# Layer 1 in blocks: where the units of a batch stand between the quads of a recommendation kernel

## The chip, the cores and the metric

The kernel runs on all 8 cores of one Trainium2 chip. Each core takes 64 of the 512 rows and writes its 64 results; the cores exchange nothing. The metric is the device time of the slowest core in microseconds, as the median of several executions. One further execution was profiled; all rows shown here come from it.

## What is computed

64 embedding tables are looked up (one row of 16 numbers for each of 64 fields), a compressed interaction network of three layers runs on the 64 embeddings, and a small tower of three dense layers turns its sums and 16 dense features into one number for each row.

```python
def _L0_rec_ref(input, W0, b0, W1, b1, W2, b2):        # input: batch, 64 fields, 16
    x_vec = input
    outs = []
    for W, b in [(W0, b0), (W1, b1), (W2, b2)]:
        z = jnp.einsum('bhd,bfd->bhfd', x_vec, input)   # products of all pairs
        B, h, f, d = z.shape
        z = z.reshape(B, h * f, d)
        x_vec = jnp.einsum('oc,bcd->bod', W, z) + b[None, :, None]
        outs.append(x_vec.sum(axis=2))
    return jnp.concatenate(outs, axis=1)                # batch, 3 * 128
z = _L0_rec_ref(e, W0, b0, W1, b1, W2, b2)              # e: the looked-up embeddings
h = jnp.concatenate([z, dense_ctx], axis=1)
h = jnp.maximum(h @ W_top1 + b_top1, 0.0)
h = jnp.maximum(h @ W_top2 + b_top2, 0.0)
y = h @ W_top3
```

## The kernel before

A core has 64 rows of 16 embedding places, so 1024 columns, cut into 8 tiles of 128 (8 rows each). Its engines run programs of their own that meet at semaphores: TensorE (PE) does the matmuls, VectorE (DVE) and ScalarE (ACT) take the results out of PSUM, GpSimd (POOL) gathers the embeddings and adds, SyncE (SP) issues most loads.

**Layer 2** is the bulk of the work. A tile has 16 quads (`layer2_quad`, L734). A quad is three matmuls of 128x512 into one of five PSUM banks (L744, L745, L748): the output of layer 1, split into a high and a low part (`x1_hi`, `x1_lo`), times a piece of the weights, split in the same way. `OWNERS` (L63) says who takes a quad out of its bank: "D" is DVE, which multiplies it by the transposed embeddings `x0t` and adds it up (`sum_quad`, L465, four instructions), "A" is ACT, which multiplies and leaves the sum to POOL (`scale_quad`, L581). Before quad n, PE waits until quad n-5 is taken (`wait_taken`, L726).

**Layer 1** goes by batches of tiles, `BATCHES` (L44): the first four of one tile, then two of two tiles. Batch g is needed by the quads of its own tiles, and its layer 1 is done during the quads of an earlier tile. A batch has four units. For unit m, DVE forms products of pairs of fields (`form(g, m)`, L423: a line of 128x512, or 128x1024 for a batch of two tiles; L435 reads one operand from PSUM for batches 0 to 2, L445 both from SBUF later) into one of four slots of `z`. PE then runs `layer1_unit(g, m)` (L708), four fp32 matmuls (eight instructions in the trace) into the bank `acc` (L718), after waiting until the form is done (L716). The last unit also adds the squares (L723), formed by ACT (`square`, L552). After it ACT takes `x1_hi` (L569) and DVE takes `x1_lo` and a sum (L454).

Three other things stand between quads on PE. `select_shifts` and `select_pairs` (L664, L677) lay out batches 1 and 2 from the gathered embeddings. `turn_x0(g)` (L687) transposes the embeddings of a batch; for batch 1 and 2 it waits until all four forms of that batch are done (L693), since it overwrites their operand; from batch 3 on it goes through `acc`, and then the first unit waits until ACT has copied it out (L715). `gram_of(T)` (L750) starts layer 3 of a finished tile.

**What sets the order.** Tables written by hand say ahead of which quad (tile, quad) each piece stands: `UNIT_AT` (L79) the units on PE, `FORM_AT` (L84) the forms on DVE, `TURN_AT` (L89) the turning on PE and its copy on ACT, `GRAM_AT` (L92) layer 3, `SPLIT_AT` and `ROUND_AT` the splitting of the layer-2 weights, of which each piece of two quads waits for its own. `X1_AT` (L101) and `SQUARE_AT` (L102) follow from `UNIT_AT`: the taking of `x1` stands where the last unit stands, the square two quads earlier. Every engine goes through the same sequence of tiles and quads and does at each place what its tables say, in order; the loop on PE is at L802 to L814, that on DVE at L500 to L513, that on ACT at L619 to L636. So DVE reaches `form(1, 3)`, which stands at (0, 9), after it has summed quad (0, 7), and `form(2, 3)`, at (1, 10), after it has summed (1, 9).

In the text (T, q) is the place ahead of quad q of tile T, and "L748 of (T, q)" is the third matmul of that quad.

Of the kernel before, what the change touches and what calls it, by code (L numbers as in the profile page):

```python
# [29 lines left out]
TILES = ROWS // P  # L30
# [9 lines left out]
UNITS, UNIT = 4, 4  # L40
# [35 lines left out]

ROUND_AT = {(0, 3): 4, (0, 6): 5, (0, 8): 6, (0, 10): 7}
SPLIT_AT = {(0, 2): 3, (0, 6): 5, (0, 11): 7}
UNIT_AT = {(0, 8): (1, 0), (0, 9): (1, 1), (0, 10): (1, 2), (0, 12): (1, 3),  # L79
# [4 lines left out]
FORM_AT = {(0, 4): (1, 0), (0, 5): (1, 1), (0, 6): (1, 2), (0, 9): (1, 3),  # L84
# [4 lines left out]
TURN_AT = {(0, 13): 1, (1, 12): 2, (2, 6): 3, (3, 4): 4, (5, 0): 5}  # L89
SHIFTS_AT, PAIRS_AT = {(0, 1): 1, (1, 1): 2}, {(0, 3): 1, (1, 3): 2}  # L90
BLOCKS_AT = {0: (0, 1), 1: (2,), 2: (3,), 3: (4,), 5: (5,)}
GRAM_AT = {(2, 4): 0, (3, 4): 1, (4, 0): 2} | {(T + 1, 13): T for T in range(3, TILES - 2)}  # L92


def earlier(places, quads):

    return {divmod(T * QUADS + q - quads, QUADS): what for (T, q), what in places.items()}

X1_AT = {at: unit[0] for at, unit in UNIT_AT.items() if unit[1] == UNITS - 1}  # L101
SQUARE_AT = {at: unit[0] for at, unit in earlier(UNIT_AT, 2).items() if unit[1] == 2}  # L102
TAKE_GRAM_AT = earlier(GRAM_AT, -1)


# [15 lines left out]
def build(nc, ids, tables, dense, w0a, w0b, w0sq, w1, w2, bias, bias1, wt1, wt1d, bt1, wt2, bt2, wt3, sel, mask, fold, out):  # L121
    x0_scratch = nc.dram_tensor("x0_scratch", (SEL_W, ROWS), F32, kind="Internal").ap()

    with ExitStack() as ctx:
# [265 lines left out]
        def _(dve):  # L390
# [26 lines left out]
            def split_w1(k):  # L417
                cols = slice(k * PIECE_COLS, (k + 1) * PIECE_COLS)
                dve.wait_ge(w1_rounded, k + 1)
                dve.tensor_tensor(w1_lo[:, cols], w1_whole[:, cols], w1_hi[:, cols].bitcast(F32),  # L420
                                  ALU.subtract).then_inc(w1_split[k], 1)
# [32 lines left out]
            def take_x1_lo(g):  # L454

                first, end = BATCHES[g]
                cols, width = slice(first * P, end * P), (end - first) * P
                dve.wait_ge(x1_hi_ready, g + 1)
                dve.scalar_tensor_tensor(x1_lo[:, cols], acc[:, 0:width], bias_sb[:, 0:1], x1_hi[:, cols].bitcast(F32),  # L459
                                         ALU.add, ALU.subtract).then_inc(x1_lo_ready, 1)  # L460
                dve.tensor_reduce(sum1_bare[:, first * TILE_B:end * TILE_B],
                                  acc[:, 0:width].rearrange("p (b d) -> p b d", d=EMBED),
                                  AX.X, ALU.add).then_inc(sum1_taken, 1)
# [36 lines left out]
            for T in range(TILES):  # L500

                dve.wait_ge(x0t_ready, batch_of(T) + 1)
                for q in range(QUADS):
# [4 lines left out]
                    if (T, q) in SPLIT_AT:  # L508
                        split_w1(SPLIT_AT[T, q])
                    if (T, q) in X1_AT:  # L510
                        take_x1_lo(X1_AT[T, q])
                    if OWNERS[T][q] == "D":
# [33 lines left out]
        def _(act):  # L546
            def round_w1(k):
                cols = slice(k * PIECE_COLS, (k + 1) * PIECE_COLS)
                act.wait_ge(w1_in[k], 16)
                act.activation(w1_hi[:, cols], w1_whole[:, cols], ACT.Copy).then_inc(w1_rounded, 1)  # L550

            def square(g):  # L552

                first, end = BATCHES[g]
                width = (end - first) * P
                if g < SELECTED:
                    act.wait_ge(xs_copied, HALVES * (g + 1))
                else:
                    act.wait_ge(x0_loaded[g], 48)
                if g > 0:  # L560
                    act.wait_ge(layer1_done, g)
                act.activation(z_sq[:, 0:width], xs[:, 0, first * P:end * P], ACT.Square).then_inc(squared, 1)

            def copy_shifts(g):

                act.wait_ge(xs_selected, g + 1)
                act.activation(xs[:, :, g * P:g * P + half], xs_ps[g][0], ACT.Copy).then_inc(xs_copied, 1)
# [7 lines left out]
            def take_x0t(g):  # L575
                first, end = BATCHES[g]
                act.wait_ge(x0t_done, g + 1)
                act.activation(x0t[:, first:end, :].rearrange("p t f -> p (t f)"),
                               turned_ps[g][:, 0:(end - first) * FIELDS], ACT.Copy).then_inc(x0t_ready, 1)
# [39 lines left out]
            for T in range(TILES):  # L619

                act.wait_ge(x0t_ready, batch_of(T) + 1)
                for q in range(QUADS):
                    if (T, q) in SHIFTS_AT:
                        copy_shifts(SHIFTS_AT[T, q])
                    if (T, q) in TURN_AT:
                        take_x0t(TURN_AT[T, q])
                    if (T, q) in ROUND_AT:
                        round_w1(ROUND_AT[T, q])
                    if (T, q) in SQUARE_AT:
                        square(SQUARE_AT[T, q])  # L630
                    if (T, q) in X1_AT:
                        take_x1_hi(X1_AT[T, q])
                    if (T, q) in TAKE_GRAM_AT:
# [22 lines left out]
        def _(pe):  # L656
# [51 lines left out]
            def layer1_unit(g, m):  # L708
                n = g * UNITS + m
                width = (BATCHES[g][1] - BATCHES[g][0]) * P  # L710
                if g > 0 and m == 0:

                    pe.wait_ge(sum1_taken, g)
                    if turned_ps[g] is acc:
                        pe.wait_ge(x0t_ready, g + 1)  # L715
                pe.wait_ge(formed, n + 1)  # L716
                for k in range(UNIT):
                    mm = pe.matmul(acc[:, 0:width], w0_sb[:, m * UNIT + k, :], z[:, n % Z_SLOTS, k, 0:width],  # L718
                                   start=m == 0 and k == 0, stop=False)
                mm.then_inc(unit_used, 1)  # L720
                if m == UNITS - 1:
                    pe.wait_ge(squared, g + 1)
                    pe.matmul(acc[:, 0:width], w0sq_sb[:, :], z_sq[:, 0:width],  # L723
                              start=False, stop=True).then_inc(layer1_done, 1)
# [9 lines left out]
            def layer2_quad(T, q):  # L734
                cols = slice(T * P, (T + 1) * P)
                n = T * QUADS + q
                bank, w = y[n % Y_BANKS], slice(q * QUAD_COLS, (q + 1) * QUAD_COLS)
                if n >= Y_BANKS:
                    wait_taken(n - Y_BANKS)
                if q == 0:  # L740
                    pe.wait_ge(x1_hi_ready, batch_of(T) + 1)
                if T == 0 and q % PIECE_QUADS == 0:
                    pe.wait_ge(w1_split[q // PIECE_QUADS], 1)
                pe.matmul(bank[:, :], x1_hi[:, cols], w1_hi[:, w], start=True, stop=False)  # L744
                pe.matmul(bank[:, :], x1_hi[:, cols], w1_lo[:, w], start=False, stop=False)  # L745
                if q == 0:
                    pe.wait_ge(x1_lo_ready, batch_of(T) + 1)
                pe.matmul(bank[:, :], x1_lo[:, cols], w1_hi[:, w], start=False, stop=True).then_inc(y_done, 1)  # L748

            def gram_of(T):  # L750

                pe.wait_ge(x2t_ready, T + 1)

                pe.wait_ge(blocks_ready, 2 + batch_of(T))

                pe.wait_ge(x0t_ready, len([bank for bank in turned_ps if bank is not acc]))
                if T > 0:
                    pe.wait_ge(gram_ready, ROW_GROUPS * T)
                for r in range(ROW_GROUPS):
                    group = slice(r * GROUP_ROWS, (r + 1) * GROUP_ROWS)  # L760
                    mm = pe.matmul(gram_ps[r][:, 0:GROUP_B * GRAM_F], x2t[group, T % 2, :],  # L761
                                   blocks[group, T].rearrange("p b f -> p (b f)"), start=True, stop=True)
                mm.then_inc(gram_done, 1)
# [38 lines left out]
            for T in range(TILES):  # L802
                for q in range(QUADS):
                    if (T, q) in SHIFTS_AT:
                        select_shifts(SHIFTS_AT[T, q])
                    if (T, q) in PAIRS_AT:
                        select_pairs(PAIRS_AT[T, q])
                    if (T, q) in TURN_AT:
                        turn_x0(TURN_AT[T, q])
                    if (T, q) in UNIT_AT:  # L810
                        layer1_unit(*UNIT_AT[T, q])
                    if (T, q) in GRAM_AT:
                        gram_of(GRAM_AT[T, q])
                    layer2_quad(T, q)  # L814

            gram_of(TILES - 2)
# [111 lines left out]
```

## Time and profile before

| what | us |
|---|---|
| median of 3 runs (lowest to highest) | 181.76 (180.76 to 181.92) |
| the profiled execution's own time | 177.56 |
| its span, slowest core (core 7) | 175.7 |
| spans of the 8 cores | 169.8 to 175.7 |
| PE busy on core 7 | 165.5 (94%) |
| DVE, ACT, POOL busy on core 7 | 125.1, 86.4, 129.1 |

The span runs from the first to the last instruction of the slowest core; the execution's own time has 1.9 us around it. A row of a timeline has the start in the span, the duration, the engine, the line and the operation, with "xN" where N neighbours are merged and, in brackets, the idle time of the engine ahead of it and what ended that. Matmuls overlap: one of 128x512 is listed with some 0.40 us, while the next starts 0.23 us after it, so distances are taken from start to start.

### The profile page before, as it was taken

The page shows a single profiled execution, that of the slowest core. Times are in us where ns is not written, and L with a number is a line of the kernel's source. Part 1 is how long each engine was busy: PE and PEld are TensorE (multiplying, and loading weights), DVE is VectorE, ACT ScalarE, POOL GpSimd, SP SyncE. Part 2 cuts the span into 40 slices and gives each one's busy share as a digit, 9 for nine tenths or more (in the row PEclk, how much of TensorE's full clock was granted, in tenths as well). Part 3 has the DMA queues.
Part 4 walks back from the last instruction along what each step waited for, and adds up shares of the span by engine and source line. Part 5 has one row for each costly group of instructions (what it writes and reads, how often), then busy time and mean ns, then how long its engine had stood idle before and what let it go on. Part 6 is the DMA issues. An engine that isn't in the chain of part 4 may idle for free.

```text
span 175.7 us, 3190 instructions; the slowest of 8 cores (169.8 to 175.7 us)
## 1 busy us (share of the span) xinstructions
PE 165.5 (94%) x1058; PEld 130.6 (74%) x1058; DVE 125.1 (71%) x360; ACT 86.4 (49%) x267; POOL 129.1 (73%) x114
## 2 busy tenths in 40 slices
PE   0798959999999999999999999999999999999995
PEld 0355647888778886888788778688877868878994
DVE  1137666389669879999998497599857967897111
ACT  2010545297535338454833568664255877752211
POOL 0866544809999999999999899999966986994000
PEclk9999975699899999999999999899999989999999
DMA  4767997015000002366001378930008860000000
GB/s 93 209 144 252 312 274 236 2 26 119 7 4 4 4 0 50 33 108 111 3 7 45 90 87 138 264 144 6 0 0 287 231 265 0 4 2 2 4 4 0
DMA packets 9314, 15.68 MB, mean 89 GB/s; under 512 B 2498, under 2 KB 7234, under 8 KB 9042
## 3 DMA queue, kind: packets, MB, share of 16 engines
q1 hardware_dynamic: 7698, 15.09, 32.3%
q0 software_dynamic: 1024, 0.26, 1.9%
q10 hardware_dynamic: 576, 0.13, 0.4%
q8 instruction: 8, 0.13, 0.3%
q14 instruction: 8, 0.07, 0.1%
HBM read 14.99 MB, written 0.49 MB: 88 GB/s over the span
## 4 chain that ended last, share of the span: by engine, by line
PE 85%; DMA 12%; issue 1%; POOL 1%; DVE 0%; ACT 0%
PE y L744 19%; PE y L748 17%; PE y L745 17%; PE acc L718 14%; DMA emb<-in_tables,rows 8%; PE gram_ps L661 3%; PE gram_ps L761 3%; DMA w_sb<-in_w0a 3%; PE y L776 2%; PE acc L776 2%; DMA ids_info<-in_ids 1%; PE gram_ps L850 1%; PE acc L723 1%; PE acc L704 1%; PE y L829 1%
## 5 line engine op out<-in xcount | busy, mean ns | idle before, releaser
L483 DVE SCALAR_TENSOR_TENSOR acc_v<-y,x0t,acc_v 128x128 f32<-128x128 f32 x264 | 73.1, 342 | 17.9 <-PE y L748 17.3
L593 ACT ACTIVATE prod<-y,x0t 128x128 f32<-128x128 f32 x216 | 61.9, 370 | 44.4 <-PE y L748 40.1
L744 PE MATMUL y<-w_hi,x_hi 128*128 128x512 f32 x128 | 56.3, 440 | 0.0
L364 POOL TENSOR_TENSOR acc_p<-acc_p,prod 128x512 f32<-128x512 f32 x38 | 50.6, 1331 | 6.9 <-ACT prod L593 3.6
L748 PE MATMUL y<-w_hi,x_lo 128*128 128x512 f32 x128 | 52.1, 407 | 0.5 <-DVE x_lo L459 0.5
L745 PE MATMUL y<-w_lo,x_hi 128*128 128x512 f32 x128 | 51.9, 406 | 0.0
L311 POOL DMA_INDIRECT emb<-in_tables,rows x32 | 35.6, 1111 | 15.9 <-DMA w_whole<-in_w 5.3
L718 PE MATMUL acc<-z,w_sb 128*128 128x128 f32 (+1 forms) x192 | 31.9, 311 | 0.7 <-DVE z L435 0.6
L718 PEld LDWEIGHTS acc<-z,w_sb 128*128 128x128 f32 x192 | 28.3, 191 | 5.3 <-issue 1.5
L744 PEld LDWEIGHTS y<-w_hi,x_hi 128*128 128x128 f32 x128 | 25.2, 197 | 8.0 <-issue 1.5
L748 PEld LDWEIGHTS y<-w_hi,x_lo 128*128 128x128 f32 x128 | 25.1, 196 | 6.7 <-DVE x_lo L459 1.0
L745 PEld LDWEIGHTS y<-w_lo,x_hi 128*128 128x128 f32 x128 | 25.3, 198 | 4.5
L445 DVE TENSOR_TENSOR z<-pair,xs 128x1024 f32<-128x1024 f32 (+1 forms) x12 | 19.9, 1659 | 0.0
L767 PE MATMUL y<-sel_sb 128*128 128x512 f32 (+1 forms) x14 | 9.1, 779 | 5.3 <-DMA sel_sb<-in_sel 5.3
L550 ACT ACTIVATE w_hi<-w_whole 128x1024 fp32r<-128x1024 f32 x8 | 8.6, 1077 | 7.0 <-DMA w_whole<-in_w 7.0
L601 ACT ACTIVATE gram<-gram_ps 128x260 f32<-128x260 f32 x15 | 8.6, 681 | 6.7 <-PE gram_ps L761 6.7
L364 POOL TENSOR_TENSOR acc_p<-prod 128x512 f32<-128x512 f32 x8 | 11.1, 1392 | 0.5
L375 POOL TENSOR_TENSOR acc_p<-acc_p,acc_v 128x512 f32<-128x512 f32 x7 | 9.9, 1408 | 0.6 <-DVE acc_v L483 0.5
L767 PEld LDWEIGHTS y<-sel_sb 128*128 128x128 f32 x14 | 3.3, 259 | 8.4 <-DMA sel_sb<-in_sel 5.3
L420 DVE TENSOR_TENSOR w_lo<-w_whole,w_hi 128x1024 fp32r<-128x1024 f32 x6 | 7.5, 1243 | 2.9 <-ACT w_hi L550 2.9
L319 POOL TENSOR_TENSOR w_lo<-w_whole,w_hi 128x1024 fp32r<-128x1024 f32 x2 | 4.8, 2378 | 5.5 <-ACT w_hi L550 5.5
L481 DVE TENSOR_SCALAR acc_v<-y,x0t 128x128 f32<-128x128 f32 x24 | 6.9, 341 | 0.0
(81 smaller groups left out, 115.1 us busy)
## 6 DMA issues: line engine op xcount, KB each, us to landing
w_whole<-in_w SPq DMA_DIRECT2D x8, 512.0 KB, 9.2
w_early<-in_w SPq DMA_DIRECT2D x1, 2048.0 KB, 20.6
z<-in_w SPq DMA_DIRECT2D x1, 2048.0 KB, 10.5
w_sb<-in_w0a SPq DMA_DIRECT2D x2, 512.0 KB, 4.9
gram<-in_w0b SPq DMA_DIRECT2D x2, 512.0 KB, 6.3
xs<-x_scratch SPq DMA_DIRECT2D x2, 512.0 KB, 9.2
pair<-x_scratch SPq DMA_DIRECT2D x4, 256.0 KB, 12.0
xs<-in_wt SPq DMA_DIRECT2D x1, 768.0 KB, 12.1
```

Of the source, the lines that this page charges most:

```text
L311: pool.indirect_dma_start(out=emb[:, n * EMBED:(n + 1) * EMBED], out_offset=None, in_=tables, in_offset=bass.IndirectOffsetOnAxis(ap=rows[ ...
L364: pool.tensor_tensor(acc_p[:], sum_of, prod[:, (first + a) % PRODS], ALU.add).then_inc(added, 1)
L375: pool.tensor_tensor(acc_p[:], acc_p[:], acc_v[:, par], ALU.add).then_inc(added, 1)
L445: dve.tensor_tensor(z[:, n % Z_SLOTS, :, 0:width], operand.rearrange("p (k n) -> p k n", k=1).to_broadcast([P, UNIT, width]), xs[:, :, col ...
L483: op = dve.scalar_tensor_tensor(acc_v[:, par, k, :], y_f, x0t[:, T, f:f + 1], bias1_rows[:, :] if first else acc_v[:, par, k, :], ALU.mult ...
L550: act.activation(w1_hi[:, cols], w1_whole[:, cols], ACT.Copy).then_inc(w1_rounded, 1)
L593: op = act.activation(prod[:, mine % PRODS, k, :], y[n % Y_BANKS][:, k * HID:(k + 1) * HID], ACT.Copy, scale=x0t[:, T, f:f + 1])
L718: mm = pe.matmul(acc[:, 0:width], w0_sb[:, m * UNIT + k, :], z[:, n % Z_SLOTS, k, 0:width], start=m == 0 and k == 0, stop=False)
L744: pe.matmul(bank[:, :], x1_hi[:, cols], w1_hi[:, w], start=True, stop=False)
L745: pe.matmul(bank[:, :], x1_hi[:, cols], w1_lo[:, w], start=False, stop=False)
L748: pe.matmul(bank[:, :], x1_lo[:, cols], w1_hi[:, w], start=False, stop=True).then_inc(y_done, 1)
L767: pe.matmul(fill_ps[:, 0:times * P], sel_sb[:, 0:P], sel_sb[:, 0:P].rearrange("p (r n) -> p r n", r=1).to_broadcast([P, times, P]), start= ...
```

## The change

All of it is in the tables and in the order of one loop. For batches 1 to 3 all four units, the squares and (for batches 1 and 2) the turning stand at one place: (0, 11), (1, 12) and (2, 12). For batches 4 and 5 the units stand in pairs, at (3, 7) and (3, 12), and at (5, 5) and (5, 13). The turning of batch 3 goes from (2, 6) to (2, 5), where the first `gram_of` comes too, that of batch 5 from (5, 0) to (5, 1). At one place PE now does turning, gram, units. `FORM_AT`, the places of the forms on DVE, stays as it is.

```diff
-UNIT_AT = {(0, 8): (1, 0), (0, 9): (1, 1), (0, 10): (1, 2), (0, 12): (1, 3),
-           (1, 7): (2, 0), (1, 9): (2, 1), (1, 11): (2, 2), (1, 13): (2, 3),
-           (2, 7): (3, 0), (2, 9): (3, 1), (2, 11): (3, 2), (2, 13): (3, 3),
-           (3, 6): (4, 0), (3, 8): (4, 1), (3, 10): (4, 2), (3, 12): (4, 3),
-           (5, 4): (5, 0), (5, 6): (5, 1), (5, 8): (5, 2), (5, 11): (5, 3)}
+UNITS_AT = {(0, 11): (1, (0, 1, 2, 3)), (1, 12): (2, (0, 1, 2, 3)), (2, 12): (3, (0, 1, 2, 3)),
+            (3, 7): (4, (0, 1)), (3, 12): (4, (2, 3)), (5, 5): (5, (0, 1)), (5, 13): (5, (2, 3))}
 FORM_AT = {(0, 4): (1, 0), (0, 5): (1, 1), (0, 6): (1, 2), (0, 9): (1, 3),
            (1, 4): (2, 0), (1, 6): (2, 1), (1, 8): (2, 2), (1, 10): (2, 3),
            (2, 4): (3, 0), (2, 6): (3, 1), (2, 8): (3, 2), (2, 10): (3, 3),
            (3, 3): (4, 0), (3, 5): (4, 1), (3, 7): (4, 2), (3, 9): (4, 3),
            (4, 15): (5, 0), (5, 1): (5, 1), (5, 3): (5, 2), (5, 6): (5, 3)}
-TURN_AT = {(0, 13): 1, (1, 12): 2, (2, 6): 3, (3, 4): 4, (5, 0): 5}
+TURN_AT = {(0, 11): 1, (1, 12): 2, (2, 5): 3, (3, 4): 4, (5, 1): 5}
-GRAM_AT = {(2, 4): 0, (3, 4): 1, (4, 0): 2} | {(T + 1, 13): T for T in range(3, TILES - 2)}
+GRAM_AT = {(2, 5): 0, (3, 4): 1, (4, 0): 2} | {(T + 1, 13): T for T in range(3, TILES - 2)}
...
-X1_AT = {at: unit[0] for at, unit in UNIT_AT.items() if unit[1] == UNITS - 1}
-SQUARE_AT = {at: unit[0] for at, unit in earlier(UNIT_AT, 2).items() if unit[1] == 2}
+X1_AT = {at: g for at, (g, units) in UNITS_AT.items() if UNITS - 1 in units}
+SQUARE_AT = {at: g for at, (g, units) in earlier(UNITS_AT, 2).items() if UNITS - 1 in units}
...
                     if (T, q) in TURN_AT:
                         turn_x0(TURN_AT[T, q])
-                    if (T, q) in UNIT_AT:
-                        layer1_unit(*UNIT_AT[T, q])
                     if (T, q) in GRAM_AT:
                         gram_of(GRAM_AT[T, q])
+                    if (T, q) in UNITS_AT:
+                        g, units = UNITS_AT[T, q]
+                        for m in units:
+                            layer1_unit(g, m)
                     layer2_quad(T, q)
```

## Rows read from the trace of the kernel before

**Rows 1.** The page, core 7: busy time, share of the span, instructions, by engine

```profile
PE 165.5 (94%) x1058; PEld 130.6 (74%) x1058; DVE 125.1 (71%) x360; ACT 86.4 (49%) x267; POOL 129.1 (73%) x114
```

**Rows 2.** PE's waits, core 7: who, for whom, us in total, times, longest

```profile
PE acc L718 <- DVE z L435: 0.6, 2, 0.3
```

**Rows 3.** Timeline of PE, tile 1: quads, a unit, the turning

```profile
57.66 0.39 PE L748 MATMUL y<-w_hi,x_lo 128*128 128x512 f32 x1
...
58.35 0.39 PE L748 MATMUL y<-w_hi,x_lo 128*128 128x512 f32 x1
58.58 1.05 PE L718 MATMUL acc<-z,w_sb 128*128 128x128 f32 x8
...
59.93 0.40 PE L748 MATMUL y<-w_hi,x_lo 128*128 128x512 f32 x1
...
61.19 0.40 PE L748 MATMUL y<-w_hi,x_lo 128*128 128x512 f32 x1
```

**Rows 4.** Timeline of PE, tiles 0 to 4: third matmuls of quads, one unit

```profile
35.96 0.40 PE L748 MATMUL y<-w_hi,x_lo 128*128 128x512 f32 x1
...
51.64 0.39 PE L748 MATMUL y<-w_hi,x_lo 128*128 128x512 f32 x1
...
63.71 0.39 PE L748 MATMUL y<-w_hi,x_lo 128*128 128x512 f32 x1
...
70.67 0.40 PE L748 MATMUL y<-w_hi,x_lo 128*128 128x512 f32 x1
71.21 1.13 PE L718 MATMUL acc<-z,w_sb 128*128 128x128 f32 x8
...
83.89 0.40 PE L748 MATMUL y<-w_hi,x_lo 128*128 128x512 f32 x1
...
85.85 0.40 PE L748 MATMUL y<-w_hi,x_lo 128*128 128x512 f32 x1
...
113.30 0.43 PE L748 MATMUL y<-w_hi,x_lo 128*128 128x512 f32 x1
```

In order these are (0, 7), (1, 3), (1, 14), (2, 6) with the first unit of batch 3 behind it, (3, 3), (3, 4) and (4, 14). Turning and gram stand between (3, 3) and (3, 4).

**Rows 5.** Timeline of DVE, tiles 0 and 1: forms, and the sum of (1, 3)

```profile
39.30 0.68 DVE L435 TENSOR_TENSOR z<-gram_ps,xs 128x512 f32<-128x512 f32 x1
...
52.07 1.13 DVE L483 SCALAR_TENSOR_TENSOR acc_v<-y,x0t,acc_v 128x128 f32<-128x128 f32 x4 [0.80 <-PE y L748]
...
59.13 0.68 DVE L435 TENSOR_TENSOR z<-gram_ps,xs 128x512 f32<-128x512 f32 x1
```

The first is form(1, 3), the last form(2, 3).

**Rows 6.** Timeline of DVE: sums from (1, 14), sum of (2, 2), form(3, 3)

```profile
64.14 2.16 DVE L483 SCALAR_TENSOR_TENSOR acc_v<-y,x0t,acc_v 128x128 f32<-128x128 f32 x8 [0.45 <-PE y L748]
...
67.25 1.12 DVE L483 SCALAR_TENSOR_TENSOR acc_v<-y,x0t,acc_v 128x128 f32<-128x128 f32 x4
...
75.55 2.28 DVE L445 TENSOR_TENSOR z<-pair,xs 128x512 f32<-128x512 f32 x1
```

**Rows 7.** The same on core 0: sum of (2, 2), form(3, 3)

```profile
62.43 1.12 DVE L483 SCALAR_TENSOR_TENSOR acc_v<-y,x0t,acc_v 128x128 f32<-128x128 f32 x4
...
70.53 0.67 DVE L445 TENSOR_TENSOR z<-pair,xs 128x512 f32<-128x512 f32 x1
```

**Rows 8.** Timeline of DVE: forms (4, 0), (4, 1), (5, 0), (5, 1)

```profile
84.98 1.31 DVE L445 TENSOR_TENSOR z<-pair,xs 128x1024 f32<-128x1024 f32 x1
...
87.33 2.18 DVE L445 TENSOR_TENSOR z<-pair,xs 128x1024 f32<-128x1024 f32 x1
...
114.81 2.05 DVE L445 TENSOR_TENSOR z<-pair,xs 128x1024 f32<-128x1024 f32 x1
...
118.86 1.66 DVE L445 TENSOR_TENSOR z<-pair,xs 128x1024 f32<-128x1024 f32 x1
```

**Rows 9.** Timelines of PE, cores 1 and 4: batch 0's last two units

```profile
19.01 3.65 PE L718 MATMUL acc<-z,w_sb 128*128 128x128 f32 x16 [1.97 <-DVE z L435]
...
19.06 2.02 PE L718 MATMUL acc<-z,w_sb 128*128 128x128 f32 x16 [1.69 <-DVE z L435]
```

**Rows 10.** Core 1, PE by stretches: us, PE busy (x), granted clock, DMA share, GB/s

```profile
19.06:22.47 3.41, 3.41 (x16) 0.50 0.94 255
```

## The prediction

> **What bounds the kernel now.** I read the busy times first: PE is at work for 94% of the span [rows 1], so the end is set by what PE has to do and by how long it stands. Then PE's waits: of all that it waits for after the start, the forms cost it 0.6 us in two places [rows 2]. Batches 1 to 5 thus come out of DVE just in time or early, unit by unit. Then the timeline of PE around a unit, for what the breaks in the run of quads cost; and last DVE's timeline, for when each form is done, which is what decides here.
>
> **What a unit costs.** From L748 to L748, a quad with nothing ahead of it takes 58.35 - 57.66 = 0.69, over many quads 0.70. With a unit ahead it is 59.93 - 58.35 = 1.58, so the unit adds 0.89, or 0.11 for each of its 8 instructions [rows 3]. A run of 16 without any quad is listed with 2.02 on core 4 [rows 9], a unit of 8 with 1.05 [rows 3], so 8 more in a run take 0.97, 0.12 each. Breaking up the quads costs nothing, so putting the units together saves nothing by itself. The turning alone, two instructions, costs 61.19 - 59.93 - 0.70 = 0.56 [rows 3]; beside other work it could cost as little as 2 x 0.11 = 0.22, a gain of 0 to 0.34 in tiles 0 and 1. I take 0, as the array has to be switched from 64 rows back to 128 in either place.
>
> **What the change adds: PE waits for the last form of a batch.** Today PE fills the time in which DVE forms with the units already formed. Afterwards it goes through the quads ahead of the block at 0.70 each and then stands at the turning or the block until the last form is done (the turning of batch 1 and 2 waits for all four as well). DVE keeps its order, and none of its forms waits for a unit of the same batch, so a form comes at the same distance behind the quad that DVE waits for. For each block I compare the two distances, on core 7.
>
> Tile 0: L748 of (0, 7) starts at 35.96 [rows 4]. Three quads and 0.23 later PE is at (0, 11): 35.96 + 2.10 + 0.23 = 38.3. form(1, 3) ends at 39.30 + 0.68 = 39.98 [rows 5]. Stall 1.7 (with the turning cheaper, net 1.4).
>
> Tile 1: DVE waits for quad (1, 3) today, 0.80 us [rows 5], and from there on has no gap up to form(2, 3), which ends at 59.81, 8.17 after L748 of (1, 3) at 51.64 [rows 4]. PE needs 8 x 0.70 + 0.23 = 5.83 to (1, 12). Stall 2.3 (net 2.0 to 2.4).
>
> Tile 2: after the block of tile 1 the quads (1, 12) to (1, 14) come at once, and DVE is again at (1, 14) as that quad arrives. From L748 of (1, 14), 63.71 [rows 4], over the sum at 64.14 and that of (2, 2), ended 68.37, to form(3, 3), ended 77.83 [rows 6], it is 14.1. PE needs 13 x 0.70 + 0.23 plus turning and gram at (2, 5). Together they cost 85.85 - 83.89 - 0.70 = 1.26 at (3, 4), with two instructions more [rows 4], so 1.05; in all 10.4. Stall 3.7. But DVE's four forms of this batch, 0.67 to 2.28 each [rows 6, 7], depend on what GpSimd does just then: from the end of the sum of (2, 2) to the end of form(3, 3) core 7 takes 9.5, core 0 71.20 - 63.55 = 7.65 [rows 7], and with all four at 0.68 it would be 4 x 0.68 + 3 x 1.12 less 0.6 of overlap = 5.5. So the stall is 3.7, 1.9 or none; I take 2.2, near core 0. Two things come back: the first unit after the turning starts 71.21 - 70.67 = 0.54 after L748 in place of 0.23 and its first instruction is slow by 0.07, as it waits for ACT's copy of `acc` [rows 4]; this 0.38 goes. And turning and gram at one place save one switch, between 0 and the 0.56 that the turning costs alone; I take 0.3. Net 1.5 (from -0.9 to 3.3).
>
> The forms with one operand in PSUM (L435) took 0.68 in both tiles [rows 5]; those with both in SBUF (L445) took 0.67 to 2.28 [rows 6, 7]. The Trainium skill, "SBUF — State Buffer", section "Who interferes with whom", has it that a VectorE instruction with two SBUF inputs and a GpSimd one that reads SBUF block each other, and that the later one waits for the whole of the earlier. The rows agree. By the rule all four forms could meet an addition, each then at 2.28: 5.5 + 4 x 1.6 = 11.9 for the stretch, a stall of 6.1 and a sum of 13.3 (an estimate) where the rows give 9.4.
>
> Tile 3, first pair: PE is at (3, 7) 8 quads and 1.26 + 0.23 after L748 of (2, 14): 7.1. DVE reaches the end of the sum of (3, 2) as in tile 2, 0.43 + 4.23 = 4.7 after it [rows 6], and form(4, 1) ends 89.51 - 84.98 = 4.5 after the start of form(4, 0) [rows 8], so at 9.1. Stall 2.0; with forms of 1.31 only 1.1, with two of 2.2 it is 2.9. Second pair: DVE gets quad (3, 8) only after the first pair, needs 0.43 + 1.12 + 1.31 = 2.8 from its L748 to the end of form(4, 3), and PE needs 3 x 0.70 + 0.23 = 2.3 to (3, 12). Stall 0.45, with a form of 2.18 1.3.
>
> Tile 5: form(5, 1) ends at 120.52 [rows 8], 7.2 after L748 of (4, 14) at 113.30 [rows 4]. PE needs 6 x 0.70 + 0.23 and the turning, 0.56 + 2 x 0.11, in all 5.2. Stall 2.0, with forms of 1.31 only 0.9; I take 1.4. At (5, 13) the forms are long done, and three quads (2.1) stand between the block and (6, 0), as today in tile 1 without a wait.
>
> Sum of the stalls: 1.7 + 2.3 + 1.5 + 2.0 + 0.45 + 1.4 = 9.4; with all lower ends 4.9, with all upper ends 13.6.
>
> **What lies behind these waits.** On PE everything is in order, so each stall delays all that follows; nothing on PE is idle later to pay it back [rows 1, 2]. Behind DVE's wait for `x1_hi` at the block stand only sums of quads that PE makes after the block; behind ACT's, the same. During a block (four units and squares, 34 x 0.11 = 3.8) DVE empties its banks and then idles; that costs nothing by itself, but it is why DVE does not get ahead of the next batch's forms. GpSimd gets its inputs later and has more room. SP's loads for the end start with the last squares, about two quads later, with 30 us to go.
>
> **The clock.** A stall also lets TensorE's clock fall. On core 1 PE stood 1.97 us, and the granted clock was then 0.50 (1.2 GHz) for 3.41 us; the 16 instructions took 3.65, against 2.02 on core 4 after 1.69 us of idle time [rows 9, 10]. A fall costs 1.6. Of my stalls, those of tiles 1, 2 and 3 are about 2 or above. I count two falls, 3.2; none to four: 0 to 6.5.
>
> **The sum.** 9.4 + 3.2 = 12.6 on the profiled execution: 177.56 to 190.2. The median of the runs shown is 4.2 above it; the added waits don't depend on what makes that up, so I add them to the median: 181.76 + 12.6 = 194.4, own range 192 to 197.5.
>
> **Rivals.**
> (a) The stalls come, the clock holds. For it: 1.69 us of idle time left it up [rows 9]. 181.76 + 9.4 = 191.1. Chance 0.25.
> (b) Core 7's forms in tile 2 (3.7 in place of 2.2) and four falls: 9.4 + 1.5 + 6.5 = 17.4, so 199.1. Chance 0.14.
> (c) Later stalls shrink: with PE late, GpSimd is through its gathers, forms are short, and only tiles 0, 1 and 3 count, at low ends: 1.4 + 2.0 - 0.9 + 1.1 = 3.6, so 185.4. Against it: GpSimd has additions all the same. Chance 0.09.
> (d) Faster: the forms are in time, and what is left is the 0.38 at (2, 7), the merged turnings (0.3 + 2 x 0.34) and no stall: 181.76 - 1.4 = 180.4. It decides at (1, 12): form(2, 3) must end within 5.8 of L748 of (1, 3). Today it takes 8.17, of which five sums and four forms are each at their shortest; nothing in the diff shortens them. Chance 0.07, of which a part would only reach no change.
>
> **How the numbers follow.** The forecast has 0.45, (a) 0.25, (b) 0.14, (c) 0.09, (d) 0.07. The range 187.5 to 199 holds the forecast, nearly all of (a) and over half of (b). A measurement of this kernel tells about 1% from no change. Faster by over 1% gets 0.04 and within 1% 0.03, both from (d), slower 0.93.
>
> **What would show it.** In the profile after: PE idle ahead of L704 at (0, 11) and (1, 12), 1.5 to 2.4 us each, released by DVE's L435; ahead of L718 at (2, 12) and (3, 7), released by L445; a granted clock of 0.50 behind one or more of them; L718's distance still 0.11. It is wrong if PE shows no such idle time, if form(2, 3) ends at another distance than 8.2 from L748 of (1, 3), or if the units take less than 0.11 an instruction.

## The result, and the profile after

The changed kernel is slower: 184.08 us median of 10 runs (181.65 to 185.01), against 180.46 (177.33 to 183.43) for the kernel before; the ratio, by which it is judged here, is 1.0306 [1.0216, 1.0397]. The ratios leave out runs that were slowed by a lower clock on some cores, so 1.0306 is not the quotient of the two medians, e5 to e8 below have none, and of e6 to e9 the table takes the cores that were not slowed. On 180.46 the ratio is 5.5 us, on the forecast's 181.76 it would be 187.3. The forecast was 12.6 us more, 194.4 against 181.76, with a range from 187.5: the direction is right, the size is not. The profiled execution took 183.19 us, with a span of 181.4 on core 6.

The page, core 6, answers to [rows 1]. PE has as much to do as before, 165.5 us, in a longer span, so all that was added is time in which PE stands or runs slower:

```profile
PE 165.5 (91%) x1058; PEld 130.6 (72%) x1058; DVE 121.9 (67%) x360; ACT 85.8 (47%) x267; POOL 128.8 (71%) x114
```

PE's waits, core 6 (who, for whom, us in total, times, longest), answer to [rows 2]. Lines are three lower than before: L715 is the unit, L701 the turning, L741, L742 and L745 the quad, L432 and L442 the forms.

```profile
PE gram_ps L701 <- issue: 2.2, 1, 2.2
...
PE acc L715 <- DVE z L432: 1.6, 2, 1.3
...
PE y L741 <- DVE w_lo L417: 0.7, 1, 0.7
PE gram_ps L701 <- DVE z L432: 0.7, 1, 0.7
```

L715's 1.6 belong to batch 0, before any quad. New are 2.2 and 0.7 at the turning and 0.7 for a piece of the layer-2 weights (`w_lo`); no wait for L442, the forms of batches 3 to 5, stands in the list of this core. Timelines of PE and then of DVE, core 6, tile 0:

```profile
38.16 0.39 PE L745 MATMUL y<-w_hi,x_lo 128*128 128x512 f32 x1
...
39.56 0.40 PE L745 MATMUL y<-w_hi,x_lo 128*128 128x512 f32 x1
40.68 0.47 PE L741 MATMUL y<-w_hi,x_hi 128*128 128x512 f32 x1 [0.73 <-DVE w_lo L417]
...
42.32 0.40 PE L701 MATMUL gram_ps<-sel_sb,xs 64*128 64x64 f32 x2 [0.70 <-DVE z L432]
42.65 5.47 PE L715 MATMUL acc<-z,w_sb 128*128 128x128 f32 x32
```

```profile
39.31 1.23 DVE L417 TENSOR_TENSOR w_lo<-w_whole,w_hi 128x1024 fp32r<-128x1024 f32 x1 [0.67 <-ACT w_hi L547]
40.45 1.12 DVE L480 SCALAR_TENSOR_TENSOR acc_v<-y,x0t,acc_v 128x128 f32<-128x128 f32 x4
41.49 0.68 DVE L432 TENSOR_TENSOR z<-gram_ps,xs 128x512 f32<-128x512 f32 x1
```

The first row is L745 of (0, 7). With no units to do at (0, 8) to (0, 10), PE first catches up with the splitting of the weights for quad (0, 10) and then with form(1, 3). `OWNERS` gives quad (0, 7) to ACT, so what DVE does ahead of form(1, 3) is that splitting and the sum of (0, 6), the row between them. The turning starts 0.15 after that form. Tile 1, the same two views:

```profile
56.70 0.39 PE L745 MATMUL y<-w_hi,x_lo 128*128 128x512 f32 x1
...
62.27 0.39 PE L745 MATMUL y<-w_hi,x_lo 128*128 128x512 f32 x1
64.89 0.40 PE L701 MATMUL gram_ps<-sel_sb,xs 64*128 64x64 f32 x2 [2.22 <-issue]
65.22 3.84 PE L715 MATMUL acc<-z,w_sb 128*128 128x128 f32 x32
68.89 0.39 PE L720 MATMUL acc<-z_sq,w0sq_sb 128*128 128x128 f32 x2
```

```profile
57.13 1.13 DVE L480 SCALAR_TENSOR_TENSOR acc_v<-y,x0t,acc_v 128x128 f32<-128x128 f32 x4 [0.80 <-PE y L745]
...
64.11 0.68 DVE L432 TENSOR_TENSOR z<-gram_ps,xs 128x512 f32<-128x512 f32 x1
```

From quad (1, 3), at 56.70, DVE has no gap up to form(2, 3), which ends at 64.79. PE was through with its quads at 62.27 and stood 2.22 us. The releaser is given as "issue", but the turning starts 0.10 after the form, which ended last. The 32 instructions of the block have the same pitch as a unit alone, 0.11. Tiles 2, 3 and 5, PE and then DVE:

```profile
81.17 0.40 PE L745 MATMUL y<-w_hi,x_lo 128*128 128x512 f32 x1
81.40 3.73 PE L715 MATMUL acc<-z,w_sb 128*128 128x128 f32 x32
...
94.14 3.62 PE L715 MATMUL acc<-z,w_sb 128*128 128x256 f32 x16
...
101.09 3.62 PE L715 MATMUL acc<-z,w_sb 128*128 128x256 f32 x16
...
124.89 3.71 PE L715 MATMUL acc<-z,w_sb 128*128 128x256 f32 x16
```

```profile
77.19 2.31 DVE L442 TENSOR_TENSOR z<-pair,xs 128x512 f32<-128x512 f32 x1
...
82.16 0.73 DVE L442 TENSOR_TENSOR z<-pair,xs 128x512 f32<-128x512 f32 x1
```

Nothing here stands in brackets: block and pairs begin 0.23 after the last quad. The block at (2, 12) begins at 81.40 while its last form ends only at 82.89. One place is not so on every core. In the pair at (3, 7) the second unit waits for its form on core 7:

```profile
85.47 1.89 PE L715 MATMUL acc<-z,w_sb 128*128 128x256 f32 x8
88.06 1.99 PE L715 MATMUL acc<-z,w_sb 128*128 128x256 f32 x8 [0.70 <-DVE z L442]
```

On cores 0 and 3 the second unit begins 0.49 after the instruction ahead of it in place of 0.22, and the pair takes 0.37 longer; on the other five there is no such break. Last, core 2 by stretches (us, PE busy, granted clock, DMA share, GB/s):

```profile
58.30:60.60 2.30, 0.07 (x2) 1.00 0.05 4
61.79:65.20 3.41, 3.41 (x18) 0.50 0.00 0
65.20:70.00 4.80, 4.80 (x29) 1.00 0.31 30
```

Behind the idle stretch in tile 1 the granted clock fell to 0.50 (1.2 GHz) for 3.41 us, as on cores 1, 4 and 5; on core 6 it had fallen in tile 0, where the block took 5.47 in place of 3.84, and it held in tile 1.

For the experiments PE's way is cut at third matmuls of quads. Each number is a core's distance between the two, less (1 - granted clock) times the length of each slowed stretch in it, and of that the median over the cores. (0, 15) to (1, 3) is 5.23 to 5.26 in every kernel, (6, 0) to (7, 15) 22.5 wherever the clock held. In tile 3, the column "to (3,15)", cores of one kernel differ: before, five have 19.7 and three 20.3 to 20.8.

| kernel | (0,7) to (0,15) | (1,3) to (1,15) | to (2,15) | to (3,15) | to (5,3) | to (6,0) |
|---|---|---|---|---|---|---|
| before | 9.93 | 12.76 | 16.69 | 19.73 | 16.38 | 17.22 |
| after | 11.65 | 14.93 | 16.07 | 19.78 | 16.43 | 17.34 |
| e1 | 10.91 | 12.70 | 16.84 | 19.78 | 16.44 | 17.24 |
| e2 | 9.93 | 14.96 | 16.02 | 20.75 | 16.44 | 17.24 |
| e3 | 9.93 | 12.76 | 16.00 | 21.19 | 16.44 | 17.54 |
| e4 | 11.65 | 14.89 | 17.79 | 22.92 | 16.41 | 19.14 |
| e6 | 11.65 | 13.18 | 16.02 | 19.78 | 16.44 | 17.24 |
| e7 | 9.92 | 12.76 | 16.00 | 20.6 | 16.10 | 17.23 |
| e8 | 9.93 | 12.70 | 17.48 | 19.78 | 16.43 | 17.24 |
| e9 | 9.93 | 12.75 | 15.95 | 20.67 | 16.06 | 17.25 |

After less before: +1.72 in tile 0, +2.17 in tile 1, -0.62 in tile 2, and 0.22 in all that follows, so +3.5. In tile 3 the three cores whose clock held in tiles 0 and 1 (0, 3 and 7) take 20.15, 20.14 and 20.73, the others 19.8 or less. What is left of the 5.5, 2.0, is put down to the clock, which e10 and e11 test.

### The profile page after: what moved, and what is told of

Same layout as the page of the kernel before. It is cut to its first block, busy times and chain, and to the rows that moved or that the text cites. A ratio compares the mean times of both kernels' runs of the same rounds, so it can differ in the third digit from the quotient of the medians.

```text
span 181.4 us, 3190 instructions; the slowest of 8 cores (173.2 to 181.4 us)
## 1 busy us (share of the span) xinstructions
PE 165.5 (91%) x1058; PEld 130.6 (72%) x1058; DVE 121.9 (67%) x360; ACT 85.8 (47%) x267; POOL 128.8 (71%) x114
## 4 chain that ended last, share of the span: by engine, by line
PE 80%; DMA 12%; issue 2%; DVE 2%; ACT 2%; SPq 0%; DVEq 0%
PE y L741 17%; PE y L745 16%; PE y L742 16%; PE acc L715 15%; DMA emb<-in_tables,rows 4%; DMA w_whole<-in_w 4%; PE gram_ps L658 3%; PE gram_ps L758 3%; DMA w_sb<-in_w0a 2%; PE y L773 2%; PE acc L773 2%; DMA ids_info<-in_ids 1%; ACT w_hi L547 1%; PE gram_ps L849 1%; PE acc L720 1%
## 5 line engine op out<-in xcount | busy, mean ns | idle before, releaser
L741 PE MATMUL y<-w_hi,x_hi 128*128 128x512 f32 x128 | 54.1, 422 | 2.6 <-ACT x_hi L569 1.9
L745 PE MATMUL y<-w_hi,x_lo 128*128 128x512 f32 x128 | 51.8, 404 | 0.5 <-DVE x_lo L456 0.5
L742 PE MATMUL y<-w_lo,x_hi 128*128 128x512 f32 x128 | 51.4, 402 | 0.0
L308 POOL DMA_INDIRECT emb<-in_tables,rows x32 | 34.6, 1082 | 18.6 <-DMA w_whole<-in_w 4.9
L715 PE MATMUL acc<-z,w_sb 128*128 128x128 f32 (+1 forms) x192 | 31.7, 325 | 1.6 <-DVE z L432 1.6
L741 PEld LDWEIGHTS y<-w_hi,x_hi 128*128 128x128 f32 x128 | 24.7, 193 | 11.4 <-ACT x_hi L569 2.7
L715 PEld LDWEIGHTS acc<-z,w_sb 128*128 128x128 f32 x192 | 28.3, 203 | 5.3 <-DVE w_sb L412 2.1
L745 PEld LDWEIGHTS y<-w_hi,x_lo 128*128 128x128 f32 x128 | 24.7, 193 | 6.9 <-DVE x_lo L456 1.0
L742 PEld LDWEIGHTS y<-w_lo,x_hi 128*128 128x128 f32 x128 | 24.8, 194 | 5.1
L442 DVE TENSOR_TENSOR z<-pair,xs 128x1024 f32<-128x1024 f32 (+1 forms) x12 | 17.1, 1424 | 0.0
L456 DVE SCALAR_TENSOR_TENSOR x_lo<-acc,bias_sb,x_hi 128x128 fp32r<-128x128 f32 (+1 forms) x6 | 2.4, 394 | 16.5 <-ACT x_hi L569 16.5
L372 POOL TENSOR_TENSOR acc_p<-acc_p,acc_v 128x512 f32<-128x512 f32 x7 | 9.0, 1286 | 2.6 <-DVE acc_v L480 2.6
L417 DVE TENSOR_TENSOR w_lo<-w_whole,w_hi 128x1024 fp32r<-128x1024 f32 x6 | 7.4, 1239 | 4.9 <-ACT w_hi L547 4.8
L569 ACT ACTIVATE x_hi<-acc,bias_sb 128x128 fp32r<-128x128 f32 (+1 forms) x6 | 2.4, 400 | 17.3 <-PE acc L720 17.3
```

The costliest lines, as they stand in the source:

```text
L308: pool.indirect_dma_start(out=emb[:, n * EMBED:(n + 1) * EMBED], out_offset=None, in_=tables, in_offset=bass.IndirectOffsetOnAxis(ap=rows[ ...
L372: pool.tensor_tensor(acc_p[:], acc_p[:], acc_v[:, par], ALU.add).then_inc(added, 1)
L442: dve.tensor_tensor(z[:, n % Z_SLOTS, :, 0:width], operand.rearrange("p (k n) -> p k n", k=1).to_broadcast([P, UNIT, width]), xs[:, :, col ...
```

## The experiments

**The theory:** the cost lies in tiles 0 and 1 alone, where the turning stands at the head of the block and waits for all four forms, and in the clock that falls behind that wait. At the later places each unit waits for its own form, so the first units cover the last form. **Rivals:** the later places cost too, hidden in another form; or the clock has no part in it, and the waits are all.

**e1, the turning behind the units.**

```diff
-                    if (T, q) in TURN_AT:
+                    if (T, q) in TURN_AT and (T, q) not in UNITS_AT:
                         turn_x0(TURN_AT[T, q])
...
                         for m in units:
                             layer1_unit(g, m)
+                        if (T, q) in TURN_AT:
+                            turn_x0(TURN_AT[T, q])
```

> The changed kernel, but at (0, 11) and (1, 12) the turning stands behind the four units. Theory A: what the change costs is the turning ahead of the units, which waits for all four forms, 1.4 us in tile 0 and 2.4 us in tile 1, and the clock that falls behind it. With the units first, unit m waits for its own form alone, and the last form has 3 x 0.89 us more. So PE has no idle time over 0.3 us at either place, and the ratio to the kernel before is 0.996 (0.985 to 1.005), as the wait of 0.38 us at (2, 7) and one switch of 0.35 us are gone. Rival B: it is the blocks that cost, as VectorE and ScalarE run dry during 3.8 us of layer 1: then the ratio stays at 1.02 to 1.03.

Measured: 178.34 against 176.91, ratio 1.0072 [1.0028, 1.0116]. PE's timeline in tile 1, core 0:

```profile
55.65 0.39 PE L745 MATMUL y<-w_hi,x_lo 128*128 128x512 f32 x1
55.88 3.73 PE L715 MATMUL acc<-z,w_sb 128*128 128x128 f32 x32
59.45 0.39 PE L720 MATMUL acc<-z_sq,w0sq_sb 128*128 128x128 f32 x2
59.76 0.43 PE L701 MATMUL gram_ps<-sel_sb,xs 64*128 64x64 f32 x2
```

The 2.2 us are gone: the block begins 0.23 behind the quad, at 55.88, where form(2, 3) on DVE begins only at 57.48. Tile 1 is back at 12.70. So it was the place of the turning, not the grouping, that cost there. But e1 isn't at 0.996: in tile 0 a wait of 0.74 for the splitting (L417) at (0, 10) stays, and tile 2 takes 0.8 more than in the changed kernel. On core 0 that is 0.34 ahead of quad (2, 11) and 0.47 in the block, where the fourth unit waits 0.20 for its form. Ahead of (2, 11) cores 4 and 5 list a wait, 0.18 and 0.90, for a bank that DVE hasn't emptied.

**e2, tile 0 as before** (single units at (0, 8), (0, 9), (0, 10), (0, 12), turning at (0, 13)).

```diff
-UNITS_AT = {(0, 11): (1, (0, 1, 2, 3)), ...
+UNITS_AT = {(0, 8): (1, (0,)), (0, 9): (1, (1,)), (0, 10): (1, (2,)), (0, 12): (1, (3,)), ...
-TURN_AT = {(0, 11): 1, ...
+TURN_AT = {(0, 13): 1, ...
```

> The changed kernel with batch 1 (units, squares, turning in tile 0) where it was before. Theory A: the 1.4 us in tile 0 go, the 2.4 us in tile 1 and a fall of the clock behind them on some cores stay: ratio 1.008 to 1.017 to the kernel before. Rival B (blocks as such): one block of three fewer, 1.02.

Measured: ratio 1.0179 [1.0128, 1.0229]. Tile 0 is back at 9.93, tile 1 keeps its 14.96. Tile 3 takes 1.0 more than before in the median: 21.4 on four cores, where PE waits 1.16 inside the pair at (3, 7).

**e3, tiles 0 and 1 as before** (e2, and batch 2 singly at (1, 7), (1, 9), (1, 11), (1, 13)).

```diff
+            (1, 7): (2, (0,)), (1, 9): (2, (1,)), (1, 11): (2, (2,)), (1, 13): (2, (3,)),
```

> The changed kernel with batches 1 and 2 where they were before, so that what is left is the block at (2, 12), the pairs in tiles 3 and 5 and the turning at (2, 5). Theory A: no stall over 0.7 us is left, ratio 0.996 (0.985 to 1.005). The prediction as it stands on record has 5.4 us of stalls in these places (tile 2: 1.5 net, tile 3: 2.5, tile 5: 1.4), ratio 1.03. Rival B: ratio 1.01 to 1.02.

Measured: ratio 1.0126 [1.0072, 1.0180], not below 1. Both tiles are as before, and the gain of 0.7 in tile 2 is there; but tile 3 takes 1.5 more than before. PE's timeline, core 2, at the pair of (3, 7) (lines two higher than in the changed kernel), where six of the seven other cores show 0.75 to 1.16 in brackets:

```profile
87.79 1.89 PE L717 MATMUL acc<-z,w_sb 128*128 128x256 f32 x8
90.82 1.99 PE L717 MATMUL acc<-z,w_sb 128*128 128x256 f32 x8 [1.14 <-DVE z L444]
```

So the theory was too simple: the pair at (3, 7) does cost, between its units, as soon as PE comes to it earlier. In the changed kernel the delay of tiles 0 and 1 pays for most of it: 0.4 is left on cores 0 and 3, 1.0 on core 7 and nothing on the five whose clock had fallen. The same holds in e10 and e11: each of the 16 cores has the break of 0.37 in this pair where its clock had held in tiles 0 and 1, and none where it had fallen.

**e4, the wait that the prediction had in mind:** the first unit of a block or pair waits for the last form of it.

```diff
-            def layer1_unit(g, m):
+            def layer1_unit(g, m, last=None):
...
-                pe.wait_ge(formed, n + 1)
+                pe.wait_ge(formed, g * UNITS + (m if last is None else last) + 1)
...
-                            layer1_unit(g, m)
+                            layer1_unit(g, m, units[-1])
```

> The changed kernel, but the first unit of every block or pair waits until the last form of that block or pair is done. That is what the prediction took for granted. If that was its only wrong step, the waits it named turn up here: ahead of the first unit at (2, 12) about 1.5 us (DVE's chain came out at 11.9 us behind L748 of (1, 14), PE's way at 10.4), at (3, 7) 1 to 2.9, at (3, 12) 0.45 to 1.3, at (5, 5) 0.9 to 2.0, and the time rises by 4 to 7 us over the changed kernel, with falls of the clock, to a ratio of 1.05 to 1.07. If there was another wrong step (forms ready earlier than worked out), the ratio stays near the changed kernel's 1.03.

Measured: 187.9, ratio 1.0568 [1.0510, 1.0627]. PE's timeline, core 6, at (2, 12), (3, 7), (3, 12) and (5, 5):

```profile
79.87 3.81 PE L715 MATMUL acc<-z,w_sb 128*128 128x128 f32 x32 [1.77 <-DVE z L442]
...
94.07 3.69 PE L715 MATMUL acc<-z,w_sb 128*128 128x256 f32 x16 [1.23 <-DVE z L442]
...
101.78 3.72 PE L715 MATMUL acc<-z,w_sb 128*128 128x256 f32 x16 [0.53 <-DVE z L442]
...
127.49 3.69 PE L715 MATMUL acc<-z,w_sb 128*128 128x256 f32 x16 [1.64 <-DVE z L442]
```

These are 5.2 us where the prediction had 2.2 + 2.0 + 0.45 + 1.4 = 6.05, place by place within 0.8; the other seven cores have some 1.46, 1.75, 0.90 and 1.64, in all 5.75. With the other wait, its stalls would have come; in the kernel as it is, PE doesn't stand ahead of the block or the pairs. The falls of the clock that were expected behind these waits didn't come: it fell behind none of the four on any core.

**e5 and e10, work in the wait.** Fp32 matmuls of the selection matrix, 2.31 us, go into `acc` ahead of the turning at (1, 12); the first unit overwrites them. e10 is e5 again, beside e11, the changed kernel again, on one chip.

```diff
+            def fill_acc(g):
+                pe.wait_ge(sum1_taken, g)
+                for times in (QUAD, QUAD, 2):
+                    pe.matmul(acc[:, 0:times * P], sel_sb[:, 0:P], ...
...
+                    if (T, q) == (1, 12):
+                        fill_acc(2)
                     if (T, q) in TURN_AT:
```

> The changed kernel with three idle fp32 matmuls (10 x 128 columns, some 2.1 us) ahead of the turning at (1, 12), into the bank acc, which the units overwrite; the wait for form(2, 3) stays as long. Theory: the fall of the granted clock to 0.50 behind the wait in tile 1 (four of eight cores in the profile of the changed kernel, 1.63 us each) comes from PE's idle time there. Then no core shows 0.50 in the stretch of the block, tile 1 takes as long as without a fall (14.9 to 15.0 us from L748 of (1, 3) to that of (1, 15)), and the ratio is 1.015 to 1.028 against the changed kernel's 1.031. Rival: the fall has another cause (then cores still fall), or the slowest core is one that had not fallen (then the time stays).

> The same kernel as in the first run with filling matmuls ahead of the turning at (1, 12), now beside the changed kernel in the same job. Theory: no core falls to 0.50 in tile 1, tile 1 takes 15.0 us on every core, and the time is 0.5 to 1.6 us under that of the changed kernel in this job. Rival: the slowest core is one whose clock would have held; then the two are within 0.5 us.

> The changed kernel, for the run with filling matmuls to be held against in the same job. Expected: ratio 1.025 to 1.04 to the kernel before; some cores with a granted clock of 0.50 in tile 1 (16.6 us there), the others 14.97.

Measured: e5 184.93 us, without a ratio, and no core at 0.50 in tile 1. e10 179.75 us, ratio 1.0177 [1.0120, 1.0234]; e11 182.51, ratio 1.0342 [1.0263, 1.0421]. PE on core 2 of e10, and on core 2 of e11:

```profile
62.29 2.31 PE L771 MATMUL acc<-sel_sb 128*128 128x512 f32 x6
64.68 0.40 PE L701 MATMUL gram_ps<-sel_sb,xs 64*128 64x64 f32 x2
65.01 3.84 PE L715 MATMUL acc<-z,w_sb 128*128 128x128 f32 x32
```

```profile
60.94 0.40 PE L701 MATMUL gram_ps<-sel_sb,xs 64*128 64x64 f32 x2 [2.22 <-issue]
61.27 5.47 PE L715 MATMUL acc<-z,w_sb 128*128 128x128 f32 x32
```

The same core from 55 to 72 us, e10 and then e11 (us, PE busy, granted clock, DMA share, GB/s):

```profile
55.00:72.00 17.00, 16.93 (x99) 1.00 0.17 3
```

```profile
55.00:72.00 17.00, 14.78 (x76) 0.90 0.18 15
```

The turning starts no earlier with the fill, 2.62 behind the last quad's L745 against 2.61; only the clock holds, and the block takes 3.84 in place of 5.47. In e11 it fell in tile 1 on seven of eight cores, in e10 on none. The kernel's time is 182.51 - 179.75 = 2.8 us less, more than expected and more than one fall of 1.63. In the two traces the median core is only 1.4 faster from (0, 7) to (7, 15), 124.2 against 125.6, as tile 3 takes 0.38 more where the clock held. Where the other 1.4 comes from was not shown; it may be that the slowest core is often one with two falls (core 3 of e11 had 6.83 us at 0.50). The rest, 179.75 against 176.82, is 2.9 us, near the waits' 3.5.

**e6, the forms of batch 2 earlier.**

```diff
-            (1, 4): (2, 0), (1, 6): (2, 1), (1, 8): (2, 2), (1, 10): (2, 3),
+            (1, 4): (2, 0), (1, 5): (2, 1), (1, 6): (2, 2), (1, 7): (2, 3),
```

> The changed kernel with batch 2's forms at (1, 4), (1, 5), (1, 6), (1, 7) in place of (1, 4), (1, 6), (1, 8), (1, 10). Theory: the wait at (1, 12) is DVE's chain of five sums and four forms behind quad (1, 3), less PE's 5.8 us; without two of the sums in it form(2, 3) ends some 6.1 us behind L748 of (1, 3) in place of 8.2, the idle time ahead of the turning falls from 2.22 to under 0.5 us, no core's clock falls there, and the ratio is 1.008 to 1.02. Rival: something else holds the turning (the copy of the shifts, a bank): idle time and ratio stay.

Measured: 182.91 against 182.04, without a ratio. Tile 1 takes 13.18 in place of 14.93, with the turning in the same place: it is the last form that PE stood for.

**e7, one block only:** e3, and batches 4 and 5 singly as before, so that of the change the block at (2, 12), the turning and gram at (2, 5), and `GRAM_AT` (5, 0) for tile 3 with the turning of batch 5 stand.

```diff
+            (3, 6): (4, (0,)), (3, 8): (4, (1,)), (3, 10): (4, (2,)), (3, 12): (4, (3,)),
+            (5, 4): (5, (0,)), (5, 6): (5, (1,)), (5, 8): (5, (2,)), (5, 11): (5, (3,))}
```

> The kernel before with only the parts of the change that its profile shows as gains: batch 3 in one block at (2, 12) with its turning beside the gram at (2, 5); and, in the same manner, the gram of tile 3 moved to (5, 0), beside the turning of batch 5. All other units and turnings stand as in the kernel before. Theory: tile 2 takes 16.0 us in place of 16.7 from L748 of (1, 15) to that of (2, 15), as with the changed kernel, tile 3 has no wait as its units are single again (19.7), one more switch of 0.35 goes: 1.0 us less, ratio 0.994 (0.988 to 1.000). Rival: with a block in tile 2 VectorE is late for tile 3 whatever stands there: 21 us in tile 3, ratio 1.005.

Measured: 181.53 against 182.04, without a ratio. Tile 2 is 0.7 shorter than before, tile 3 0.9 longer.

**e8, e1 with the weights for (0, 10) split a quad earlier.**

```diff
-ROUND_AT = {(0, 3): 4, (0, 6): 5, ...
+ROUND_AT = {(0, 3): 4, (0, 5): 5, ...
-SPLIT_AT = {(0, 2): 3, (0, 6): 5, ...
+SPLIT_AT = {(0, 2): 3, (0, 5): 5, ...
```

> The changed kernel with the turning behind the units, as in the run of that name, and the rounding and splitting of weight piece 5 one place earlier ((0, 5) in place of (0, 6)). Theory: of the 1.2 us that are left there, 1.0 is PE's wait ahead of quad (0, 10) for that piece, as no unit stands ahead of quads 8 to 10 any more; it goes, and the ratio falls from 1.007 to 1.002 (0.996 to 1.007). Rival: another thing holds quad (0, 10): no change.

Measured: 180.76 against 182.04, without a ratio. Tile 0 takes 9.93, the 0.98 less than in e1 that were missing; tile 2 takes 0.64 more than in e1. PE's timeline, core 4, tile 2:

```profile
70.42 0.50 PE L741 MATMUL y<-w_hi,x_hi 128*128 128x512 f32 x1 [0.77 <-DVE acc_v L480]
```

PE now waits 0.70 to 0.88 for a bank that DVE hasn't emptied, on six cores; in e1 it did so on two. DVE asks back part of the time saved in tile 0.

**e9, the kernel before with the merged switches only.**

```diff
-TURN_AT = {(0, 13): 1, (1, 12): 2, (2, 6): 3, (3, 4): 4, (5, 0): 5}
+TURN_AT = {(0, 13): 1, (1, 12): 2, (2, 5): 3, (3, 4): 4, (5, 0): 5}
-GRAM_AT = {(2, 4): 0, (3, 4): 1, (4, 0): 2} | {(T + 1, 13): T for T in range(3, TILES - 2)}
+GRAM_AT = {(2, 5): 0, (3, 4): 1, (4, 0): 2, (5, 0): 3} | {(T + 1, 13): T for T in range(4, TILES - 2)}
```

> The kernel before, all units at their single places, with the turning of batch 3 one quad earlier, at (2, 5), beside the gram of tile 0, and the gram of tile 3 at (5, 0), beside the turning of batch 5. Theory: three pieces of PE time go: the 0.38 us wait for the copy of acc at (2, 7) and two switches of 0.35 and 0.3. Tile 2 takes 16.0 us in place of 16.7 from L748 of (1, 15) to that of (2, 15), tiles 4 and 5 16.1 in place of 16.4 from (3, 15) to (5, 3). What is open is whether VectorE, then later against PE, gives it back in tile 3, as in the run with one block (20.6 there against 19.7 before): if so tile 3 takes 20.3 to 20.6 and the ratio is 0.998 to 1.002; if not, it stays under 20.0 and the ratio is 0.993 to 0.997.

Measured: ratio 1.0002 [0.9941, 1.0062]. Tile 2 is 0.74 shorter, 0.3 are saved behind tile 3, and tile 3 is 0.9 longer. PE's timeline on core 6 shows a part of that, the turning at (3, 4):

```profile
82.77 0.54 PE L704 MATMUL acc<-sel_sb,xs 64*128 64x64 f32 x3 [0.40 <-DMA pair<-x_scratch]
```

PE is there before the embeddings of batch 4 have landed, 0.40 here, 0.83 on core 3, 2.29 on core 2; core 7 waits 0.50 for a form instead. No version was measured faster than the kernel before; the medians of e7 and e8 lie below the one beside them, but without a ratio they don't show it.

## Why the prediction missed

| term | predicted | measured |
|---|---|---|
| tile 0 | 1.7 | 1.72 |
| tile 1 | 2.3 | 2.17 |
| tile 2 | 2.2 - 0.38 - 0.3 = 1.5 | -0.62 |
| tile 3 | 2.0 + 0.45 | 0.05; on three cores 0.4 to 1.0 |
| tile 5 | 1.4 | 0.17 |
| clock | 3.2 | 2.0 as the rest of 5.5; 2.8 by e10 and e11 |

**The step that failed** is the sentence that PE "stands at the turning or the block until the last form is done". It holds for the turning, which waits for all four forms, and there both sizes came out. For a block or pair without a turning ahead it is wrong: L716 of the kernel before, `pe.wait_ge(formed, n + 1)`, is in each unit and asks for that unit's form alone. The unit ahead of the last one lasts some 1.7 in a pair (which is listed with 3.62), the three ahead of it in a block 3 x 0.89 = 2.67; the stalls of 2.2, 2.0, 0.45 and 1.4 lie below that, but for the first pair in tile 3. There the prediction's 4.7 + 4.5 is 9.2 and not 9.1, so its stall is 2.1, and 0.4 of it is left over; this is the break of 0.37 on cores 0 and 3. At (2, 12) the last form ended 1.49 after the block had begun and 1.2 before PE came to its unit. e4 puts in the wait that was assumed and gets 5.2 to 5.75 us for 6.05; the distances of DVE were sized about rightly, the place where PE waits was not. Of the 7.1 us by which the sum was too high, 5.75 are tiles 2, 3 and 5, where 5.35 was predicted and -0.40 measured, and 1.2 the clock. The prediction used a wait that stands in each unit as if it stood once ahead of the block.

**Tile 0** came out at 1.72 where 1.7 was predicted, but not as one wait. form(1, 3) ended 42.17 - 38.16 = 4.01 behind L745 of (0, 7), read as 4.02 before, and that end set the sum. Of the waiting, 0.70 is for the form; 0.73 is for the splitting of weights at (0, 10), of which the prediction says nothing. e1 shows what the form hid: with its wait gone, 0.98 remained (10.91 against 9.93), and e8, which splits earlier, is back at 9.93.

**Tile 1** went as told: form(2, 3) ended 64.79 - 56.70 = 8.09 behind L745 of (1, 3), predicted 8.17; PE stood 2.22 us. Of the other signs that the prediction named, the idle time at (0, 11) came at 0.70, and that ahead of the units at (2, 12) and (3, 7) did not come.

**A reading** that was wrong without harm: the 0.6 us that PE waited for forms [rows 2] lies in batch 0, ahead of any quad, and not after the start. On core 7 of the kernel before, PE waits for no form between quads.

**The merged turning and gram** gave back 0.62 in tile 2 where 0.38 + 0.3 was predicted; the pitch of 0.11 in a block held. With the stall of 2.2 not there, this is all of tile 2.

**The clock** fell once among the quads on five of eight cores (in tile 1 on four, in tile 0 on one), not twice, as two of the three stalls that were to bring it down didn't come; a fall over a whole block cost 1.63 [rows 9 have it as 3.65 against 2.02], and 0.37 of it came back in tile 3.

**The forms.** Those with one operand in PSUM again took 0.68, those with two in SBUF 0.73 (at 82.16) to 2.31 (at 77.19) for the same shape; beside the one of 2.31 GpSimd had two operations on SBUF tiles, from 77.08 to 78.95. This agrees with the rule in the Trainium skill, "SBUF — State Buffer", "Who interferes with whom", that a VectorE instruction with two SBUF inputs and a GpSimd one that reads SBUF get in each other's way; the estimate by it, 13.3, shared the wrong step.

**The rivals.** (c), 185.4, has the nearest time, but for another reason: it had the later forms become short. In fact the units ahead of them cover them. (a) and (b) count all the stalls, as the forecast does, and fail by the same step. (d) failed where it was to decide: form(2, 3) was 2.3 late at (1, 12).

## What to carry to other kernels

When pieces are put together in one place, ask of each instruction there what it waits for, one by one: a group whose members wait singly hides most of its last input behind its own first members, and one whose first instruction waits for everything hides none of it, so the step that needs all goes last. A stall in a dense TensorE program costs its length and can cost the clock behind it: here 2.22 us and, on the cores whose clock fell, 1.63 more. And where a second engine has little slack, time saved on the first is not yet won: look at the next thing that the earlier arrival runs into (here a form, a bank, a load), one tile further on.

## What the runs showed of the hardware

One idle stretch of 2.22 us between dense matmuls let the granted clock fall to 0.50 (1.2 GHz), mostly for 3.41 us, on four of eight cores of the changed kernel, two of e2, six of e4 and seven of e11; on core 0 of the changed kernel the same 2.22 us did nothing (the block took 3.84). So the length of the wait alone doesn't decide it. Behind e4's waits of 0.53 to 1.77 us in tiles 2, 3 and 5 it fell on no core. e10's matmuls in the wait, whose result is overwritten, kept the clock at 1.00 on all eight cores in tile 1, without any wait ending earlier, and the kernel was 2.8 us faster, of which the traces account for 1.4.
